# Attention: the order of rotation and maximum pieces on VectorE, and the PSUM banks of the first pair's query chunks

### Which function is being tuned?

```python
x = _layernorm(x + _L0_attn_ref(x, ...), axis=-1)
x = _layernorm(x + _L0_ffn_ref(x, ...), axis=-1)
x = _layernorm(x + _L1_attn_ref(x, ...), axis=-1)
x = _layernorm(x + _L1_ffn_ref(x, ...), axis=-1)

# in _L1_attn_ref, b = 2, H = 16, NOPE = 128, ROPE = 64, VD = 128
q = (x @ wq).reshape(b, s, H, QH).transpose(0, 2, 1, 3)
q_nope, q_pe = (q[..., :NOPE], q[..., NOPE:])
...
q_pe = _rope(q_pe, cos, sin)
...
scores = jnp.einsum('bhqd,bhkd->bhqk', qs, ks_) * scale
scores = jnp.where(causal, scores, jnp.finfo(scores.dtype).min)
attn = jax.nn.softmax(scores, axis=-1)
out = jnp.einsum('bhqk,bhkd->bhqd', attn, v)
```

### What does the change do?

VectorE works through each step's list in TensorE's order, so the rotation comes ahead of the step's maximum pieces. In the opening the four chunks go to banks 0 to 3, which hold scores later, in place of all to bank 5; their products wait for no rotation, and one wait ahead of the first scores covers all four rotations.

```diff
-        pv_ps, q_ps = bank[:, 4, :], bank[:, 5, :]
+        pv_ps = bank[:, 4, :]
+        q_bank = lambda n, k: bank[:, 5, :] if n else bank[:, k, :]
...
                 def query(item):
-                    if n * QC + k:
+                    if n:
                         pe.wait_ge(sin_sb, n * QC + k)
...
-                            mm = nc.tensor.matmul(q_ps, w_hl[:, ws, kc, h * P:(h + 1) * P],
+                            mm = nc.tensor.matmul(q_bank(n, k), w_hl[:, ws, kc, h * P:(h + 1) * P],
...
                 for y in range(8):
                     piece(("piece", 0, y))
+                pe.wait_ge(sin_sb, QC)
                 scores(0, 0)
...
-                        nc.vector.tensor_tensor(swapped[o:o + 32, c % 2], q_ps[i:i + 32], sin[i:i + 32, cols], ALU.mult)
+                        nc.vector.tensor_tensor(swapped[o:o + 32, c % 2], q_bank(n, k)[i:i + 32], sin[i:i + 32, cols], ALU.mult)
...
-                    nc.vector.tensor_tensor(raw[:, c % 2], q_ps, cos[:, cols], ALU.mult).then_inc(sin_sb, 1)
+                    nc.vector.tensor_tensor(raw[:, c % 2], q_bank(n, k), cos[:, cols], ALU.mult).then_inc(sin_sb, 1)
...
-                    items = aside(n, x)
-                    if items and items[0][0] == "query":
-                        items[0:2] = items[1::-1]
-                    for item in items:
+                    for item in aside(n, x):
                         beside(item)
```

### What did one profiled run look like?

The page is one execution under the profiler, slowest core; times in us unless marked ns, Lnnn a source line. Parts: engine busy times, 40 slices in busy tenths (PEclk is TensorE's granted clock), DMA queues, the critical chain, the costliest instruction groups (busy, mean ns, idle before and its releaser), DMA issues. The chain is left out here.

```text
span 1402.4 us, 18855 instructions
## 1 busy us (share of the span) xinstructions
PE 1188.5 (85%) x5570; PEld 877.9 (63%) x5625; DVE 789.7 (56%) x1712; ACT 697.6 (50%) x1325; POOL 956.0 (68%) x700
## 2 busy tenths in 40 slices
PE   6983688999995469999999997779999999998797
PEld 5873555555553336767767675746667766677686
DVE  4468722222221756666766672847666676663566
ACT  3220123233321227677776785237777777785242
POOL 2024868888884648778887776648777887777454
PEclk9985889999998569999999999969999999999899
DMA  9449235555555300000000000000000000002001
GB/s 325 135 136 240 90 64 79 81 81 82 79 80 92 118 15 4 5 8 9 8 6 3 1 1 13 8 8 8 1 8 8 9 8 1 1 1 66 1 16 46
DMA packets 66512, 68.22 MB, mean 49 GB/s; under 512 B 15072, under 2 KB 59680, under 8 KB 66304
## 3 DMA queue, kind: packets, MB, share of 16 engines
q1 hardware_dynamic: 48336, 43.36, 10.5%
q0 software_dynamic: 15168, 20.72, 9.5%
q10 hardware_dynamic: 2928, 3.15, 0.7%
HBM read 46.10 MB, written 21.10 MB: 48 GB/s over the span
## 5 line engine op out<-in xcount | busy, mean ns | idle before, releaser
L1529 POOL TENSOR_TENSOR att_prob_lo<-att_prob,att_prob_hi 128x1024 fp32r<-128x1024 f32 (+1 forms) x160 | 347.1, 2174 | 85.7 <-ACT att_prob_hi L1457 85.7
L1358 PE MATMUL all_bank<-att_q_hl,sequence_k_hl 128*128 128x512 f32 (+1 forms) x960 | 257.1, 378 | 0.0
L1381 PE MATMUL all_bank<-att_prob_hi,sequence_v_hl 128*128 128x512 f32 (+1 forms) x640 | 190.4, 379 | 16.8 <-ACT late_oT L1469 15.3
L1450 ACT ACTIVATE att_prob<-all_bank 128x1024 f32<-128x1024 f32 (+1 forms) x160 | 150.0, 938 | 86.0 <-PE all_bank L1364 81.8
L1358 PEld LDWEIGHTS all_bank<-att_q_hl,sequence_k_hl 128*128 128x128 f32 x960 | 172.1, 191 | 28.3
L1341 PE MATMUL all_bank<-sequence_k_hl,att_q_hl 128*128 128x512 f32 (+3 forms) x384 | 170.1, 448 | 8.1 <-DVE att_peak L1577 6.0
L1457 ACT CAST att_prob_hi<-att_prob 128x1024 fp32r<-128x1024 f32 (+1 forms) x160 | 154.3, 964 | 5.1
L1328 PE MATMUL all_bank<-sequence_x_hl,sequence_w_hl 128*128 128x512 f32 x384 | 115.1, 438 | 48.1 <-DVE all_xT L1567 40.5
L917 PE MATMUL all_bank<-early_w_gu,moe_xgT 128*128 x316 | 148.8, 554 | 3.6 <-issue 2.5
L882 POOL DMA_INDIRECT sums<-moe_y,early_slot_far x79 | 125.4, 1588 | 36.3 <-issue 17.8
L1381 PEld LDWEIGHTS all_bank<-att_prob_hi,sequence_v_hl 128*128 128x128 f32 x640 | 112.7, 189 | 41.0 <-issue 22.1
(11 more groups left out here) (245 smaller groups left out, 2175.3 us busy)
## 6 DMA issues: line engine op xcount, KB each, us to landing
sequence_w_raw<-wqk_rows SPq DMA_DIRECT2D x16, 256.0 KB, 2.7
early_w_gu<-in_gate SPq DMA_DIRECT2D x16, 224.0 KB, 5.9
early_w_gu<-in_up SPq DMA_DIRECT2D x16, 224.0 KB, 6.0
early_w_down<-in_down SPq DMA_DIRECT2D x1, 3584.0 KB, 21.4
sums<-early_zero SPq DMA_DIRECT2D x18, 128.0 KB, 3.7
all_xT<-in_xT SPq DMA_DIRECT2D x4, 512.0 KB, 7.7
all_x_tok<-in_x SPq DMA_DIRECT2D x1, 2048.0 KB, 16.4
x_rows<-all_x_tok SPq DMA_DIRECT2D x4, 512.0 KB, 3.0
```

Source lines behind the costliest of these rows:

```text
L1358: nc.tensor.matmul(ps, k_hl[:, ks, j * P:(j + 1) * P], q_hl[n % 2][:, qs, :, i * BW + q0:(i + 1) * BW], start=g == 0, stop=False)
L1381: mm = nc.tensor.matmul(out, v_hl[:, vs, j, :], part[:, u % 3, half * WIDE:half * WIDE + 2 * w].rearrange("p (h m) -> p h m", h=2), start= ...
L1450: nc.scalar.activation(prob[:, u % 2, 0:w], s_ps[u % 2][:, 0:w], ACT.Exp, scale=SCALE).then_inc(prob_sb, 1)
L1529: nc.gpsimd.tensor_tensor(prob_lo[:, u % 3, 0:w], prob[:, u % 2, 0:w], prob_hi[:, u % 3, 0:w].bitcast(F32), ALU.subtract).then_inc(lo_sb, 1)
```

### How long did it take before?

| | us |
|---|---|
| median of 3 runs (range) | 1399.17 (1397.67 to 1401.56) |
| profiled execution's time / span | 1404.18 / 1402.4 |
| PE / DVE / ACT / POOL busy over the span | 1188.5 / 789.7 / 697.6 / 956.0 |
| query products (L1328) on PE: busy / idle before them | 115.1 / 48.1, of that 40.5 waiting for DVE L1567 (48 times) |
| POOL's add (L1506): idle before it, waiting for DVE L1567 | 82.0 |
| DVE's waits for maximum pieces (L1577 / L1580) | 134.2 / 69.9 |
| one rotation on DVE: two multiplies L1564, one L1567 | 1.40 and 0.69 |

### Faster or slower?

The kernel now needs 3.4% less time.

The changed kernel takes 1351.94 us, median of four runs (1350.92 to 1353.34), against 1400.37 us for the kernel before (1397.67 to 1401.87). The ratio is 0.9657, 95% interval 0.9637 to 0.9677: 48.4 us saved, where some 30 were forecast.

The account below looks back on a forecast made before the run. TensorE was taken to bound the kernel in the middle of a pass; 22 us from the steps plus 10 us from the openings made 32 us, less 2 us for slower-clocked opening products, giving 1369 us, range 1357 to 1386 us.

Parts of the forecast that it names:

- the main cause: Query steps: VectorE rotating first frees the one PSUM bank before TensorE's next query product, so that wait of 11.3 us vanishes.
- the main term: Query products in the pairs: 0.66 us each at 42 products, about 28 us, counted as 22 us.
- the opening: Start of each pass: with four banks products run on, last rotation ends about 5 us earlier, 10 us for both passes.
- the 2 us taken off: Openings: 2 us deducted from the sum of 32 us for slower-clocked opening products.
- the steps' term: Query steps of the pairs: about 28 us from 42 products at 0.66 us each, counted as 22 us.
- the other wait: Mid-pass, 580 to 860 us: TensorE idles 6.7 us for ScalarE's copies of the sums; no gain counted from it.
- the deduction of 6 us for GpSimd: Fullest steps: GpSimd, needing nearly 5 us, may give a little back, so 22 us is counted instead of about 28.
- The way that the time might have ended slower: Query steps: late maxima hold TensorE's pieces and ScalarE's spreading, 1.4 us in each of 56, ending at 1440 us; slower 0.04.

### Why was the prediction right or wrong?

The measured time is 1352 us; forecast were 1369 us and at least 1357. The direction, the place and the main cause were right. The step that failed is the size of the main term, what TensorE gains in the pairs when its wait for the bank goes: 42 waits of 0.66 us less 6 us, 22 us, were forecast, and some 41 measured.

**The main cause.** Before the change TensorE could not issue a query product until VectorE had rotated the previous chunk out of the one PSUM bank, and VectorE did a maximum piece first. With the rotation first the bank is free in time, though with less to spare than forecast. The forecast set a rotation of 2.1 us against almost 4 us of TensorE's other work; that work is 2.8 to 3.4 us, and the rotations end 0.5 to 1.0 us before the next query product starts. The steps that hold a pair's query products got 2.73 us shorter (from 5.48, 5.85 and 5.19 us to 4.41, 4.87 and 4.51) and the pair's period fell from 43.78 to 40.47 us, twelve times. With the new order alone the kernel took 1360.4 us against 1402.3. With both changes in, but TensorE held before the second to fourth query product of a pair until VectorE was through with the maxima (and the reciprocal) of the step before, it took 1378.6 us: 27 of the 48 us lost through that wait alone.

**Right: the opening, its size in part by luck.** The forecast was that four banks let the opening's products run on, that two slots and GpSimd then set the pace, with VectorE's last rotation ending about 5 us earlier, and that a slower clock takes 2 of the 10 us for both passes. The rotations ended 5.5 us earlier (13.9 against 19.4 us behind the first product), and the openings together got 8.3 us shorter. That this meets the forecast's 8 so closely is luck. The same new openings stand in six traces, and in them both together are 7.1 to 11.6 us shorter than in the kernel before: least where the second has a granted clock of 0.62, most where it has 0.75 or 0.77. With the four banks but the old order the kernel took 1389.7 us, 12.6 us saved (7.7 to 14.4), of which the two openings are 11.6. No row stood behind the 2 us taken off; the clock of the first opening shows such a loss in the profiled run. Windows of the first opening before, cut at the second group of maximum pieces, and then the same of after:

```profile
493.20:512.90 19.70, 10.88 (x26) 7.18 (x26) 8.61 (x15) 1.85 (x3) 7.45 (x7) 0.59 0.05 14
512.90:526.00 13.10, 11.13 (x37) 6.71 (x38) 7.96 (x26) 8.46 (x18) 6.59 (x5) 0.78 0.07 20
```

```profile
491.80:506.00 14.20, 7.87 (x26) 6.00 (x26) 8.59 (x15) 1.86 (x3) 7.41 (x7) 0.74 0.07 19
506.00:520.60 14.60, 12.82 (x36) 7.83 (x37) 8.09 (x26) 8.40 (x18) 6.61 (x5) 0.67 0.08 18
```

The first part is 5.5 us shorter, the second 1.5 us longer, at a mean clock of 0.67 instead of 0.78, after TensorE had idled 4.5 us for a maximum (before, 2.1 us).

**Wrong: the size of the steps' term.** The forecast took 11.3 us of idle time over 17 products, 0.66 us each, times 42, for 28 us, and then took off 6 us for GpSimd. Measured are 41 us: twelve pairs with 3.31 us each and two first pairs with 0.8 us each. Three things were missed.

First, a wait costs more than the idle time that TensorE's matmul row shows. One wait in the timeline before, and the same place after:

```profile
662.20 0.39 PE L1364 MATMUL all_bank<-att_minus,all_bf 128*128 128x512 bf16 x1
663.31 0.96 PE L1328 MATMUL all_bank<-sequence_x_hl,sequence_w_hl 128*128 128x512 f32 x3 [0.72 <-DVE all_xT L1567]
```

```profile
649.40 0.39 PE L1365 MATMUL all_bank<-att_minus,all_bf 128*128 128x512 bf16 x1
649.43 0.58 PE L1329 MATMUL all_bank<-sequence_x_hl,sequence_w_hl 128*128 128x512 f32 x1
```

From start to start it is 1.11 us with the wait and 0.03 without: 1.08 us, where the row says 0.72. The matmul before it is shown as 0.39 us long although the next can start 0.03 us behind it, and idle time is counted only from its end. The three waits of a pair read 2.1 us and cost 2.73, 0.91 each and not 0.66. The trace before held the better number, the weight loads' idle time for the same wait between 580 and 860 us:

```profile
PEld all_bank L1328 <- DVE all_xT L1567: 16.1, 17, 1.1
```

That is 0.95 us each. The Trainium skill, "Perfetto Trace Analysis", section "Tensor Engine Instruction (MATMUL, LD_WEIGHTS)", says that a matmul's end is estimated from its size and not observed; the row of 0.39 us whose successor can start 0.03 us behind it agrees. The Trainium skill, "Perfetto Trace Analysis", section "Identifying the Most-Contended Engine", advises, for judging how close TensorE is to its limit, weight-load busy time over matmul busy time; here the weight loads' idle time was the nearer measure of a wait too (0.95 us against 0.91 measured).

Second, the other wait was thought untouched. It was 6.7 us between 580 and 860 us, for ScalarE's copies of the sums, and over the kernel it fell from 15.3 to 8.3 us. VectorE, ahead with its rotation, also does the reciprocals sooner, for which ScalarE's copies waited 1.40 us in a pair and now wait 0.23, and ScalarE gets the rotated chunks earlier. Which of the two counts for more was not separated. The rest of each pair got 0.58 us shorter, 7 us over twelve, and TensorE's idle time for the copies fell by 0.5 us in a pair.

Third, the deduction of 6 us for GpSimd was a cost that did not come, but for a reason that the forecast lacked. GpSimd really has no slack in the short query steps. When only the first chunk's add of a pair was held back by 1.4 us, the other three adds came 1.3 us late too and the kernel took 1365.2 us; when all adds were held, 1383.9 us, with the query steps as short as ever. The change escapes this because the same early rotation starts GpSimd's run earlier, 4.0 us behind the first query product instead of 5.5. So the gain has two conditions, the bank free early and the first add early, and their shares do not add: taking away either loses 13 to 32 us.

In the other direction, the forecast counted the first pair of each pass as a full one; it saves 0.8 us, not 3.3. It has more maximum pieces beside its queries than a later pair (29 matmuls against 24), and there TensorE's waits for the bank, 1.5 us before, gave way to waits for maxima. TensorE's waits in the first pair of the first pass after (520.63 to 564.09 us):

```profile
PE all_bank L1342 <- DVE att_peak L1582: 0.7, 1, 0.7
PE all_bank L1342 <- DVE att_peak L1579: 0.5, 1, 0.5
```

Put together, 22 us forecast, 6 us not lost after all, 5 us more in the query steps and 8 us in the rest of the pairs, first pairs included, make the 41.

**The way that the time might have ended slower.** It was that maxima taken up to 2 us later would hold TensorE's pieces and ScalarE's spreading, 1.4 us in each of 56 query steps. The forecast gave it little weight, and rightly: in the steady pair after, TensorE waits for no maximum at all. But it was not absent. In the first pair of each pass TensorE now waits 0.7 and 0.5 us for maxima, 2.4 us in all, with the new order alone as well, and that takes part of the gain there. In the openings, where four banks let the products run ahead of VectorE, the wait for maxima grew from 8.0 to 12.2 us; there it is the banks that do it, since with the new order alone it stays at 8.0.

**Open.** Between holding the first add of a pair and holding all of them the fourth add moves by only 0.3 us, yet the time grows by 19 us. The added wait itself is 0.3 us a pair; of the ten steady pairs, six take 1.6 us more than that at a lower clock, as below. Between the two traces these ten pairs make 12.6 us, the first pairs 2.7 and the openings, at a lower clock too, 2.6. Why the clock falls in some pairs and not in others was not tested.

### What carries over to other kernels?

When TensorE waits for another engine to empty a single PSUM bank, look at what that engine does first when the product ends: moving the read-out ahead of work that nobody needs yet can be almost free, as here: TensorE waited for no maximum in the steady pairs and for 2.4 us in the two first ones. The Trainium skill, "Perfetto Trace Analysis", section "Matmuls", recommends rotating independent groups through several banks; the opening did that, and with all eight banks in use the steps got the same effect from order alone. Size such a wait from start to start of the matmuls around it, or by the weight loads' idle time, and ask of every engine fed by the same event whether it has slack at the new, shorter pace.

### What did the runs show of the hardware?

TensorE's granted clock fell to its lower level (1.2 of 2.4 GHz) after a single idle time of 1.9 us inside an otherwise full stretch, and not each time. In the kernel with all of GpSimd's adds held back, each of the ten steady pairs has that same wait, for ScalarE's copies of the sums. Windows of the rest of a pair in three pairs, and of the stretch behind the wait in the second of them:

```profile
577.99:606.27 28.28, 26.40 (x132) 20.11 (x131) 19.39 (x43) 21.43 (x38) 24.38 (x16) 1.00 0.04 10
...
663.72:693.59 29.87, 27.98 (x131) 21.12 (x131) 19.39 (x43) 21.42 (x38) 24.37 (x16) 0.94 0.04 9
707.39:735.67 28.28, 26.39 (x131) 20.11 (x131) 19.39 (x43) 21.44 (x38) 24.38 (x16) 1.00 0.04 10
```

```profile
681.00:683.00 2.00, 2.00 (x6) 1.23 (x6) 0.40 (x1) 1.06 (x2) 1.48 (x2) 0.50 0.48 123
```

Two of these pairs keep full clock and take 28.28 us; the other drops to 0.50 for a few microseconds (three score matmuls take 1.48 us there, elsewhere 0.86) and takes 29.87. The drop thus adds 1.6 us to a wait of 1.9. It came in six of the ten steady pairs, and again in six of ten, with the same wait, in the kernel whose fourth add did not wait for the reciprocal. With the wait at 1.56 us, in the kernel with only the first add held back, all ten keep 1.00.
